# Attention with two heads per bank: when a finished chunk's outputs are gathered and the next chunk's queries loaded

## Chip, cores and metric

One core of a Trainium2 chip runs the whole program. The metric is the device time of one execution in microseconds (us). The engines are TensorE (PE, with its weight loads PEld), VectorE (DVE), ScalarE (ACT), GpSimd (POOL) and SyncE (SP, which here only issues transfers and waits).

## What is computed

The program is two layers, each a recurrent branch times the SiLU of a feed-forward branch, added to the input. The change touches one part of the first layer's feed-forward branch, its self-attention over 2048 tokens with 16 heads of 8 channels:

```
q, k, v = split(x @ wqkv.T + bqkv)            # 2048 tokens, 16 heads, 8 channels each
scores  = q @ k.T / sqrt(8)                    # per head, 2048 x 2048
ctx     = softmax(scores) @ v                  # per head
attn    = concat(ctx) @ wo.T + bo
x       = layernorm(x + attn)                  # then a dense mixture of 8 experts, and so on
```

## The kernel before

Queries are taken in four chunks of 512 tokens (C = 4, CH = 512). A block b is one head h of one chunk qc; blocks run chunk by chunk, 16 to a chunk, 64 in all. A block has four steps. Exact row maxima are subtracted before the exponential, so each block goes through a loop over several engines:

- TensorE computes scores for the maxima (`maxima_half`, L1624), nine steps ahead of the block's other matmuls. VectorE reduces them (`maxima`, L1099), eight reductions of 1024 columns per block.
- GpSimd combines the halves and splits the maxima into three bf16 parts (`split_maxima`, L661 to L669).
- VectorE turns them (`turn`, L1108), after the first step's reductions of the following block.
- SP writes the turned maxima to memory, m_dram (L534), waits for the landing, and reads them back into three rows of the query tile with two transfers (L540). This is `place_maxima`.
- TensorE computes the transposed scores with these rows as an extra contraction (`scores`, L1639), which waits for both reads (semaphore m_rows) at a block's first step. ScalarE takes the exponential (L834), and TensorE multiplies by the values (L1656).

The outputs of two heads share one PSUM bank, which ScalarE copies (L841) and SP stores to o_dram (`store_output`, L547), every second block. A row of ones among the values gives the denominators. When a chunk's eight stores have landed, the four partial sums are gathered: denominators (L556, two transfers of 64 KB) and outputs (L560, two of 512 KB), `gather_outputs`. GpSimd adds up both (`sum_quads`, L677 to L683), VectorE inverts the denominators (L1113, in block 8 of the next chunk), SP sends the inverses round through memory (`spread_inverses`, L565 and L570), and GpSimd multiplies (`scale_sum`, L689).

All engines work through lists written out by hand, in order: an instruction that waits holds up all behind it on its engine. SP's list per block is: place the maxima, keys for a later head (first chunk only), store a pair, and at given blocks gather or spread. SP reaches `gather_outputs` in block 2 of the next chunk, right behind the store of the last pair. GpSimd's list per block is: split the maxima, queries of a later head (first chunk only), in blocks 2 to 8 two transfers with queries of the next chunk (`load_chunk`, L483, 128 KB each, 14 for a chunk), in block 4 `sum_quads`, in block 12 `scale_sum`. TensorE waits for a chunk's loads at the chunk's first maxima (L1618).

Of the kernel before, what the change touches and what calls it, by code (L numbers as in the profile page):

```python
# [15 lines left out]
CH = 512  # L16
C = N // CH
# [3 lines left out]
H = 16  # L21
DH = P // H
PARTS = 3
PAIRS = 7
MROW = PAIRS * DH
KS = MROW + PARTS
GROUP = 64
KEYS = N // 2
VROW = DH + 1
DUO = 3 * VROW  # L30
DUOS = H // 2
VW = 32
QUADS = P // VW
BLOCKS = C * H
# [109 lines left out]
def build(nc, x, mats, cols, rows, b2, gains, pick, tri, minus, w1, w2, w_in, w_out, out):  # L144
    with ExitStack() as ctx:
# [3 lines left out]
        def sem(name):  # L149
            return ctx.enter_context(nc.semaphore(name))  # L150
# [10 lines left out]
        q_all = big[:, 0:H * N // 2].bitcast(BF16).rearrange("p (h n) -> p h n", h=H)  # L161
# [21 lines left out]
        o_parts = [w_bufs] * LATE + [big[:, 6 * N:7 * N].rearrange("p (j n) -> p j n", j=QUADS)]  # L183
# [38 lines left out]
        freed, at = {}, T * P  # L222
# [51 lines left out]
        parts_dram = nc.dram_tensor("parts_dram", [2, PARTS, P, N], BF16, kind="Internal").ap()  # L274
        m_dram = nc.dram_tensor("m_dram", [BLOCKS, P, VW], BF16, kind="Internal").ap()
        o_dram = nc.dram_tensor("o_dram", [C, P, DUOS, CH], F32, kind="Internal").ap()
# [38 lines left out]
        chunk_in = sem("chunk_in")  # L315
# [18 lines left out]
        o_back = sem("o_back")  # L334
# [113 lines left out]
        def block_of(b):  # L448

            return b // H, b % H  # L450
# [9 lines left out]
        def load_queries(eng, h, landed):  # L460

            for g in range(2):
                for a, (at, times) in enumerate(((0, 3), (3, 3), (6, 1))):
                    rows_of = slice(g * GROUP + at * DH, g * GROUP + (at + times) * DH)
                    eng.dma_start(q_all[rows_of, h, FIRST],  # L465
                                  parts_dram[0, a, h * DH:(h + 1) * DH, FIRST].partition_broadcast(times))\
                        .then_inc(landed, 16)

        def load_keys(eng, h, g):

            keys = slice(g * KEYS, (g + 1) * KEYS)
            for at, upto in ((0, 3), (3, 3), (6, 1)):
                rows_of = slice(g * GROUP + at * DH, g * GROUP + (at + upto) * DH)
                eng.dma_start(k_all[rows_of, h, :], parts_dram[1, 0:upto, h * DH:(h + 1) * DH, keys])\
                    .then_inc(k_in[h % 4], 16)

        def load_chunk(eng, qc, p):

            a = (0, 0, 0, 1, 1, 1, 2)[p]
            at = slice(qc * CH, (qc + 1) * CH)  # L480
            for g in range(2):
                rows_of = slice(g * GROUP + p * DH, g * GROUP + (p + 1) * DH)
                eng.dma_start(q_all[rows_of, :, at], parts_dram[0, a, :, at].rearrange("(h d) n -> d h n", h=H))\  # L483
                    .then_inc(chunk_in, 16)

        def load_rows(eng, k, y):

# [6 lines left out]
        def _(sp):  # L494
# [36 lines left out]
            def place_maxima(b):  # L531
                qc, h = block_of(b)
                sp.wait_ge(mt_ready, b + 1)
                sp.dma_start(m_dram[b], m_turned[:, b % 2, :]).then_inc(mt_out, 16)  # L534
                sp.wait_ge(mt_out, 16 * (b + 1))
                if b > 0:
                    sp.wait_ge(m_rows, 32 * b)
                turned = m_dram[b].rearrange("(g a t) j -> a t g j", g=P // 32, t=TC)[0:PARTS]
                for g in range(2):
                    sp.dma_start(q_all[g * GROUP + MROW:g * GROUP + KS, h, qc * CH:(qc + 1) * CH], turned)\  # L540
                        .then_inc(m_rows, 16)

            def store_output(d):
                sp.wait_ge(o_copied, d + 1)
                if d > 0:
                    sp.wait_ge(o_out, 16 * d)
                sp.dma_start(o_dram[d // DUOS, :, d % DUOS, :], o_sum[:, d % 2, :]).then_inc(o_out, 16)  # L547

            def gather_outputs(qc):
                sp.wait_ge(o_out, 16 * DUOS * (qc + 1))  # L550
                if qc > 0:
                    sp.wait_ge(ctx_ready, qc)
                quads = o_dram[qc].rearrange("(j r) g n -> r g j n", r=VW)
                for odd in range(2):
                    at = slice(odd * GROUP, (odd + 1) * GROUP)
                    sp.dma_start(den[at, :, :], quads[odd * VROW + DH].rearrange("g j (s n) -> g s j n", s=8))\  # L556
                        .then_inc(den_back, 16)
                for odd in range(2):
                    at = slice(odd * GROUP, (odd + 1) * GROUP)
                    sp.dma_start(o_parts[qc][at, :, :], quads[odd * VROW:odd * VROW + DH]  # L560
                                 .rearrange("r g j n -> (r g) j n")).then_inc(o_back, 16)

            def spread_inverses(qc):
                sp.wait_ge(den_inv, qc + 1)
                sp.dma_start(inv_dram[qc].rearrange("h (s n) -> (h s) n", s=8), den[:, 0, :]).then_inc(inv_out, 16)  # L565
                sp.wait_ge(inv_out, 16 * (qc + 1))
                sp.wait_ge(parts_sum, qc + 1)
                for odd in range(2):
                    inverses = inv_dram[qc, odd * DUOS:(odd + 1) * DUOS]
                    sp.dma_start(o_parts[qc][odd * GROUP:(odd + 1) * GROUP, 0, :],  # L570
                                 inverses.unsqueeze(0).broadcast_to([DH, DUOS, CH])).then_inc(inv_back, 16)

            for b in range(BLOCKS + 3):
                if b < BLOCKS:
                    place_maxima(b)
                if EARLY + b < H:
                    load_keys(sp, EARLY + b, 0)
                    load_keys(sp, EARLY + b, 1)
                if b >= 3 and (b - 3) % 2 == 1:
                    store_output((b - 3) // 2)  # L580
                    if (b - 3) % H == H - 1:
                        gather_outputs((b - 3) // H)
                if b > H and b % H == 9:
                    spread_inverses(b // H - 1)
                if b == BLOCKS - 1:
                    sp.wait_ge(ctx_ready, LATE)
                    for par in range(2):
                        sp.dma_start(w1_buf[:, par, :], w1[par]).then_inc(w1_in[par], 16)
                        sp.dma_start(w2_buf[:, par, :], w2[par]).then_inc(w2_in[par], 16)
            spread_inverses(C - 1)  # L590

            sp.wait_ge(post_mm, POST_MM.n("G", 0))
# [39 lines left out]
        def _(pool):  # L632
# [17 lines left out]
            def mix_gates(c):  # L650

                at = slice(c * CH, (c + 1) * CH)
                pool.wait_ge(gates_set, 2 * (c + 1))
                ch.step(nc.gpsimd.tensor_tensor(sT[:, at], sT[:, at], sig_h[:, at], ALU.add))
                nc.gpsimd.tensor_tensor(sT[:, at], sT[:, at], gate_z[:, at], ALU.mult).then_inc(gru_mix, 1)
# [13 lines left out]
                nc.gpsimd.tensor_tensor(m_cols[:, 2 * TC:3 * TC], m_rest[:, :], m_cols[:, TC:2 * TC], ALU.subtract)\  # L669
                    .then_inc(mp_ready, 1)  # L670

            def sum_quads(qc):

                at = slice(qc * CH, (qc + 1) * CH)
                pool.wait_ge(den_back, 32 * (qc + 1))
                for j in range(1, QUADS - 1):
                    ch.step(nc.gpsimd.tensor_tensor(den[:, 0, :], den[:, 0, :], den[:, j, :], ALU.add))  # L677
                nc.gpsimd.tensor_tensor(den[:, 0, :], den[:, 0, :], den[:, QUADS - 1, :], ALU.add).then_inc(den_sum, 1)
                pool.wait_ge(o_back, 32 * (qc + 1))
                parts = o_parts[qc]  # L680
                ch.step(nc.gpsimd.tensor_tensor(ctxT[:, at], parts[:, 0, :], parts[:, 1, :], ALU.add))
                ch.step(nc.gpsimd.tensor_tensor(ctxT[:, at], ctxT[:, at], parts[:, 2, :], ALU.add))
                nc.gpsimd.tensor_tensor(ctxT[:, at], ctxT[:, at], parts[:, 3, :], ALU.add).then_inc(parts_sum, 1)  # L683
# [13 lines left out]
            for b in range(BLOCKS):  # L697
                split_maxima(b)
                if b == 0:
                    mix_gates(2)  # L700
                    mix_gates(3)
                    pool.wait_ge(gru_mix, C)
                    pool.wait_ge(q_parts_out, 16 * PARTS)
                if EARLY + b < H:
                    load_queries(pool, EARLY + b, q_in[(EARLY + b) % 4])
                qc, h = block_of(b)
                if qc + 1 < C and 2 <= h < 2 + PAIRS:
                    load_chunk(pool, qc + 1, h - 2)
                if b > H and b % H == 4:
                    sum_quads(b // H - 1)  # L710
                if b > H and b % H == 12:
                    scale_sum(b // H - 1)
            nc.gpsimd.memset(gate_parts[:, :, :], 0.0).then_inc(parts_clear, 1)
            sum_quads(C - 1)
            scale_sum(C - 1)

# [1367 lines left out]
```

## Time and profile before

| | |
|---|---|
| median of 3 executions | 1161.65 us (1159.8 to 1163.22) |
| profiled execution | 1157.29 us, its span 1155.5 us |
| TensorE busy | 1068.1 us, 92% of the span |
| VectorE busy | 895.3 us, 77% |
| ScalarE busy | 814.0 us, 70% |
| GpSimd busy | 338.9 us, 29% |
| granted clock, mean | 0.966 |

Attention lies between about 70 and 690 us of the span. Busy shares are means over stages with different limits, so the time of one stage is to be read from its own stretch. "Idle before" of a group of instructions is the time in which its engine stood still ahead of it, with what ended most of that.

### The profile page before, as it was taken

The numbers are of one execution on the slowest core, as the hardware profiler recorded it, in microseconds if no ns is written. First come the engines' busy times: TensorE is split into PE (matmuls) and PEld (weight loads), VectorE is DVE, ScalarE is ACT, GpSimd is POOL, SyncE is SP. The second block draws the span as 40 slices with busy tenths as digits, with TensorE's granted clock in tenths as the row PEclk, the third lists the DMA queues.
The fourth block names the chain that finished last, engine by engine and source line by source line (L and its number), as shares of the span: only waits on it lengthen the run. The fifth ranks groups of instructions, "written<-read, shape, count | busy, mean of one in ns | idle before, by whom it ended". The sixth has DMA issues, their size and how long they took to land.

```text
span 1155.5 us, 23333 instructions
## 1 busy us (share of the span) xinstructions
PE 1068.1 (92%) x8385; PEld 456.9 (40%) x8385; DVE 895.3 (77%) x1413; ACT 814.0 (70%) x1484; POOL 338.9 (29%) x790
## 2 busy tenths in 40 slices
PE   5979999979999989999999999999999989899990
PEld 2412222212222212222222354444444454799990
DVE  3689999979999979999999954433334879756565
ACT  2669999969999979999999855433334566255553
POOL 1377653243222342222322201000000001556762
PEclk9879999989999989999999999999999979999995
DMA  3313321051100322100200026000000001567764
GB/s 116 138 37 79 81 59 41 12 89 35 36 21 22 66 44 40 31 13 24 50 22 23 21 76 249 19 19 19 18 18 18 19 19 43 160 192 241 235 189 125
DMA packets 61062, 79.73 MB, mean 69 GB/s; under 512 B 28226, under 2 KB 39466, under 8 KB 60434
## 3 DMA queue, kind: packets, MB, share of 16 engines
q1 hardware_dynamic: 47986, 62.55, 18.7%
q0 software_dynamic: 10208, 13.45, 5.0%
q10 hardware_dynamic: 2758, 2.28, 0.7%
q8 instruction: 67, 1.10, 0.4%
q14 instruction: 43, 0.35, 0.1%
HBM read 60.83 MB, written 17.37 MB: 68 GB/s over the span
## 4 chain that ended last, share of the span: by engine, by line
PE 59%; DVE 25%; DMA 6%; ACT 4%; issue 3%; POOL 2%; SPq 1%; ACTq 0%; DVEq 0%; POOLq 0%
DVE mx L1099 21%; PE PS L1656 12%; PE PS L1793 9%; PE PS L1783 9%; PE PS L1639 7%; PE PS L1986 7%; PE PS L1624 4%; PE PS L1996 3%; DMA m_dram<-m_turned 2%; PE PS L1552 1%; PE PS L1558 1%; DMA big<-m_dram 1%; ACT ctx_sb L834 1%; ACT xnT L834 1%; POOL late L720 1%
## 5 line engine op out<-in xcount | busy, mean ns | idle before, releaser
L1099 DVE TENSOR_REDUCE mx<-PS 128x1 f32<-128x1024 f32 x512 | 585.3, 1210 | 19.2 <-PE PS L1624 18.8
L1639 PE MATMUL PS<-big 59*128 59x512 bf16 x1024 | 209.8, 392 | 12.3 <-DMA big<-m_dram 12.3
L1624 PE MATMUL PS<-big 56*128 56x512 bf16 x1024 | 203.3, 385 | 9.0 <-DVE mx L1099 8.6
L834 ACT ACTIVATE xnT<-PS 128x512 f32<-128x512 f32 x340 | 182.1, 596 | 21.7 <-PE PS L1639 13.0
L834 ACT ACTIVATE xn<-PS 128x512 f32<-128x512 f32 x340 | 182.1, 596 | 19.7 <-PE PS L1639 11.0
L834 ACT ACTIVATE ctx_sb<-PS 128x512 f32<-128x512 f32 x344 | 184.1, 597 | 13.8 <-PE PS L1639 5.1
L661 POOL TENSOR_SCALAR m_top<-mx 128x1 f32<-128x1 f32 x256 | 72.4, 287 | 359.8 <-DVE mx L1099 359.2
L1229 DVE TENSOR_TENSOR ctx_sb<-big,PS 128x512 f32<-128x512 f32 x128 | 87.8, 687 | 115.5 <-PE PS L1793 70.4
L886 ACT ACTIVATE big<-PS,col_sb 128x512 f32<-128x512 f32 x128 | 87.8, 687 | 123.2 <-PE PS L1783 113.1
L720 POOL DMA_INDIRECT late<-xn_dram,gate_p x47 | 54.5, 1160 | 309.0 <-DVE gate_p L1430 271.2
L1639 PEld LDWEIGHTS PS<-big 59*128 59x128 bf16 x1024 | 55.4, 93 | 225.0 <-ACT xn L834 61.4
L1793 PE MATMUL PS<-ctx_sb,w_bufs 128*128 128x512 f32 x256 | 131.8, 596 | 1.3 <-DVE ctx_sb L1229 1.3
L1783 PE MATMUL PS<-big,w_bufs 128*128 128x512 f32 x256 | 131.8, 597 | 0.1
L1656 PE MATMUL PS<-ctx_sb,v_cols 128*32 128x256 f32 x1376 | 111.2, 396 | 3.9 <-ACT o_sum L841 3.9
L1656 PE MATMUL PS<-xn,v_cols 128*32 128x256 f32 x1360 | 109.3, 394 | 3.9 <-ACT o_sum L841 3.9
L1656 PE MATMUL PS<-xnT,v_cols 128*32 128x256 f32 x1360 | 108.7, 391 | 3.9 <-ACT o_sum L841 3.9
L1986 PE MATMUL PS<-big 128*128 128x128 f32 x752 | 92.0, 275 | 2.7 <-ACT big L988 1.3
L1986 PEld LDWEIGHTS PS<-big 128*128 128x128 f32 x752 | 87.7, 192 | 3.5 <-issue 3.5
L1793 PEld LDWEIGHTS PS<-ctx_sb,w_bufs 128*128 128x128 f32 x256 | 48.5, 191 | 64.0 <-issue 58.1
L1783 PEld LDWEIGHTS PS<-big,w_bufs 128*128 128x128 f32 x256 | 48.2, 191 | 53.4 <-issue 51.8
L465 POOL DMA_DIRECT2D big<-parts_dram x90 | 51.7, 609 | 39.5 <-DMA parts_dram<-big 39.2
L994 ACT ACTIVATE v_cols<-PS 128x512 f32<-128x512 f32 x47 | 28.1, 597 | 49.8 <-PE PS L1986 49.7
(252 smaller groups left out, 1044.9 us busy)
## 6 DMA issues: line engine op xcount, KB each, us to landing
big<-in_w_in SPq DMA_DIRECT2D x47, 512.0 KB, 4.6
o_dram<-o_sum SPq DMA_DIRECT2D x32, 256.0 KB, 2.0
big<-parts_dram POOLq DMA_DIRECT2D x42, 128.0 KB, 4.6
w_bufs<-in_w SPq DMA_DIRECT2D x16, 256.0 KB, 2.7
big<-in_w_out SPq DMA_DIRECT2D x2, 2048.0 KB, 12.6
w_bufs<-o_dram SPq DMA_DIRECT2D x6, 512.0 KB, 7.1
big<-parts_dram SPq DMA_DIRECT2D x62, 48.0 KB
big<-m_dram SPq DMA_DIRECT2D x128, 3.0 KB
```

Of the source, the lines that this page charges most:

```text
L661: ch.did(nc.gpsimd.tensor_scalar(m_top[:, u:u + 1], mx[:, b % 2, 2 * u:2 * u + 1], mx[:, b % 2, 2 * u + 1:2 * u + 2], None, ALU.max))
L720: pool.indirect_dma_start(xt[:, n % XT, :], None, xn_dram[:, :], bass.IndirectOffsetOnAxis(ap=token[:, n:n + 1], axis=0))\
L834: nc.scalar.activation(probs[i % SLOTS][:, r, :], PS[:, SB + n % SLOTS, :], ACT.Exp, scale=DH ** -0.5).then_inc(exp_done, 1)
L886: nc.scalar.activation(h_relu[:, f % 2, :], PS[:, HB + f % 2, :], ACT.Relu, bias=col_sb[:, bass.ds(COLS["b1"][0] + e * FT + f, 1)]).then_i ...
L1099: v.tensor_reduce(mx[:, b % 2, 2 * u + half:2 * u + half + 1], PS[:, MB + 2 * half:MB + 2 * half + 2, :].rearrange("p b n -> p (b n)"), AX ...
L1229: v.tensor_tensor(h_wt[:, f, :], h_relu[:, f % 2, :], PS[:, PB + slot, :], ALU.mult)\
L1624: mm = pe.matmul(PS[:, MB + 2 * half + k, :], q_all[rows_of, h, t * P:(t + 1) * P], k_all[rows_of, h, half * CH:(half + 1) * CH], start=Tr ...
L1639: pe.matmul(PS[:, SB + n % SLOTS, :], k_all[rows_of, h, at:at + P], q_all[rows_of, h, qc * CH:(qc + 1) * CH], start=True, stop=True).then_ ...
L1656: mm = pe.matmul(PS[VW * r:VW * (r + 1), PVB, at], v_cols[:, v_at:v_at + VW], probs[i % SLOTS][:, r, at], start=(odd == 0 and s == 0 and h ...
L1783: pe.matmul(PS[:, HB + f % 2, :], w1_buf[:, par, f * P:(f + 1) * P], x1T[:, c * CH:(c + 1) * CH], start=True, stop=True).then_inc(h_mm, 1)
L1793: pe.matmul(PS[:, c, :], w2_buf[:, par, f * P:(f + 1) * P], h_wt[:, f, :], start=(isinstance(e, int) and e == 0 and f == 0), stop=last and ...
L1986: mm = pe.matmul(PS[:, b + n % 2, f:f + P], w_ring[:, n % W_RING, w + f:w + f + P], xtT[:, n % 4, :], start=True, stop=True)
```

## The change

The queries of the next chunk are loaded one transfer at a time, over blocks 1 to 14 instead of two at a time over blocks 2 to 8. `gather_outputs` is split: the denominators are gathered in block 3, and the outputs quarter by quarter, two transfers of 128 KB in each of blocks 4 to 7, so that ten transfers take the place of four. The inverses are spread in block 11 instead of 9. On GpSimd `sum_quads` is split as well: denominators are added in block 5, outputs in block 9 and the product is taken in block 13 (before: 4, 4 and 12). Behind the last chunk the same ten transfers follow one another.

```diff
-        def load_chunk(eng, qc, p):
+        def load_chunk(eng, qc, p, g):
             a = (0, 0, 0, 1, 1, 1, 2)[p]
             at = slice(qc * CH, (qc + 1) * CH)
-            for g in range(2):
-                rows_of = slice(g * GROUP + p * DH, g * GROUP + (p + 1) * DH)
-                eng.dma_start(q_all[rows_of, :, at], parts_dram[0, a, :, at].rearrange("(h d) n -> d h n", h=H))\
-                    .then_inc(chunk_in, 16)
+            rows_of = slice(g * GROUP + p * DH, g * GROUP + (p + 1) * DH)
+            eng.dma_start(q_all[rows_of, :, at], parts_dram[0, a, :, at].rearrange("(h d) n -> d h n", h=H))\
+                .then_inc(chunk_in, 16)
...
-            def gather_outputs(qc):
+            def gather_denominators(qc):
                 sp.wait_ge(o_out, 16 * DUOS * (qc + 1))
                 if qc > 0:
                     sp.wait_ge(ctx_ready, qc)
...
+            def gather_quad(qc, j):
                 for odd in range(2):
-                    at = slice(odd * GROUP, (odd + 1) * GROUP)
-                    sp.dma_start(o_parts[qc][at, :, :], quads[odd * VROW:odd * VROW + DH]
-                                 .rearrange("r g j n -> (r g) j n")).then_inc(o_back, 16)
+                    rows_of = slice(j * VW + odd * VROW, j * VW + odd * VROW + DH)
+                    sp.dma_start(o_parts[qc][odd * GROUP:(odd + 1) * GROUP, j, :],
+                                 o_dram[qc, rows_of].rearrange("r g n -> (r g) n")).then_inc(o_back, 16)
...
                     store_output((b - 3) // 2)
-                    if (b - 3) % H == H - 1:
-                        gather_outputs((b - 3) // H)
-                if b > H and b % H == 9:
-                    spread_inverses(b // H - 1)
+                if H < b < BLOCKS:
+                    if b % H == 3:
+                        gather_denominators(b // H - 1)
+                    elif 4 <= b % H < 4 + QUADS:
+                        gather_quad(b // H - 1, b % H - 4)
+                    elif b % H == 11:
+                        spread_inverses(b // H - 1)
...
+            gather_denominators(C - 1)
+            for j in range(QUADS):
+                gather_quad(C - 1, j)
             spread_inverses(C - 1)
...
-            def sum_quads(qc):
-
-                at = slice(qc * CH, (qc + 1) * CH)
+            def sum_denominators(qc):
+
                 pool.wait_ge(den_back, 32 * (qc + 1))
...
-                pool.wait_ge(o_back, 32 * (qc + 1))
+
+            def sum_quads(qc):
+
+                at = slice(qc * CH, (qc + 1) * CH)
+                pool.wait_ge(o_back, 32 * QUADS * (qc + 1))
...
-                if qc + 1 < C and 2 <= h < 2 + PAIRS:
-                    load_chunk(pool, qc + 1, h - 2)
-                if b > H and b % H == 4:
+                if qc + 1 < C and 1 <= h < 1 + 2 * PAIRS:
+                    load_chunk(pool, qc + 1, (h - 1) // 2, (h - 1) % 2)
+                if b > H and b % H == 5:
+                    sum_denominators(b // H - 1)
+                if b > H and b % H == 9:
                     sum_quads(b // H - 1)
-                if b > H and b % H == 12:
+                if b > H and b % H == 13:
                     scale_sum(b // H - 1)
             nc.gpsimd.memset(gate_parts[:, :, :], 0.0).then_inc(parts_clear, 1)
+            sum_denominators(C - 1)
             sum_quads(C - 1)
             scale_sum(C - 1)
```

## Rows read from the trace of the kernel before

**Rows 1.** Costliest groups: busy us, mean ns | idle before, what ended it.

```profile
L1099 DVE TENSOR_REDUCE mx<-PS 128x1 f32<-128x1024 f32 x512 | 585.3, 1210 | 19.2 <-PE PS L1624 18.8
L1639 PE MATMUL PS<-big 59*128 59x512 bf16 x1024 | 209.8, 392 | 12.3 <-DMA big<-m_dram 12.3
...
L661 POOL TENSOR_SCALAR m_top<-mx 128x1 f32<-128x1 f32 x256 | 72.4, 287 | 359.8 <-DVE mx L1099 359.2
```

**Rows 2.** Windows, 250 to 260 us: busy time by engine, clock, DMA share, GB/s.

```profile
250.00:260.00 10.00, 4.63 (x28) 0.80 (x28) 2.45 (x2) 2.17 (x4) 5.07 (x8) 0.52 0.25 54
```

**Rows 3.** Timeline of VectorE, transpositions of maxima: start us, us, what.

```profile
230.92 0.20 DVE L1108 STREAM_TRANSPOSE m_turned<-m_cols 128x32 bf16<-128x32 bf16 x1
...
240.06 0.20 DVE L1108 STREAM_TRANSPOSE m_turned<-m_cols 128x32 bf16<-128x32 bf16 x1
...
304.65 0.20 DVE L1108 STREAM_TRANSPOSE m_turned<-m_cols 128x32 bf16<-128x32 bf16 x1
...
387.19 0.20 DVE L1108 STREAM_TRANSPOSE m_turned<-m_cols 128x32 bf16<-128x32 bf16 x1
...
458.97 0.20 DVE L1108 STREAM_TRANSPOSE m_turned<-m_cols 128x32 bf16<-128x32 bf16 x1
...
541.50 0.20 DVE L1108 STREAM_TRANSPOSE m_turned<-m_cols 128x32 bf16<-128x32 bf16 x1
...
606.10 0.20 DVE L1108 STREAM_TRANSPOSE m_turned<-m_cols 128x32 bf16<-128x32 bf16 x1
```

**Rows 4.** Timeline of SP's queue, 231 to 253 us: start, us to issue, what.

```profile
231.15 0.32 SPq L534 DMA_DIRECT2D m_dram<-m_turned  x1
235.68 1.45 SPq L540 DMA_DIRECT2D big<-m_dram  x2
237.24 0.37 SPq L547 DMA_DIRECT2D o_dram<-o_sum  x1
239.30 2.73 SPq L556 DMA_DIRECT2D den<-o_dram  x2
242.08 1.28 SPq L560 DMA_DIRECT2D w_bufs<-o_dram  x2
243.40 0.60 SPq L534 DMA_DIRECT2D m_dram<-m_turned  x1
252.50 1.51 SPq L540 DMA_DIRECT2D big<-m_dram  x2
```

**Rows 5.** TensorE's timeline at 255 us, and its waits from 375 to 420 us.

```profile
255.37 0.61 PE L1639 MATMUL PS<-big 59*128 59x512 bf16 x2 [6.76 <-DMA big<-m_dram]
...
PE PS L1639 <- DMA big<-m_dram: 5.4, 1, 5.4
```

**Rows 6.** Timelines: a GpSimd load, a plain block's maxima on SP, chunk 3's gather.

```profile
230.12 1.32 POOL L483 DMA_DIRECT2D big<-parts_dram  x2
...
221.92 0.33 SPq L534 DMA_DIRECT2D m_dram<-m_turned  x1
223.34 1.45 SPq L540 DMA_DIRECT2D big<-m_dram  x2
...
550.87 0.33 SPq L534 DMA_DIRECT2D m_dram<-m_turned  x1
556.11 1.50 SPq L540 DMA_DIRECT2D big<-m_dram  x2
```

**Rows 7.** DMA issues: queue, count, KB each, median us from issue to landing.

```profile
big<-parts_dram POOLq DMA_DIRECT2D x42, 128.0 KB, 4.6
...
w_bufs<-o_dram SPq DMA_DIRECT2D x6, 512.0 KB, 7.1
...
den<-o_dram SPq DMA_DIRECT2D x8, 64.0 KB, 4.7
```

**Rows 8.** Timelines behind the last chunk: GpSimd's product, TensorE's use of it.

```profile
705.92 1.27 POOL L689 TENSOR_TENSOR tmpT<-tmpT,big 128x512 f32<-128x512 f32 x1 [4.66 <-DMA big<-inv_dram]
...
709.87 1.06 PE L1689 MATMUL PS<-mat_sb,tmpT 128*128 128x128 f32 x8
```

## The prediction

> **What bounds the kernel now.** I read the page's costliest groups first. VectorE's row maxima (L1099) are the largest: 512 reductions, 585.3 us, and before them VectorE sat idle for only 19.2 us, 18.8 of them until TensorE had delivered scores for maxima (L1624). TensorE's score matmuls (L1639) sat idle for 12.3 us, all of it until the DMA big<-m_dram, the row maxima on their way back into the query tile [rows 1]. So attention runs at VectorE's pace, except where that small DMA is late. Which places these are, the waits of TensorE tell: one of 6.76 us before 255.37 us, one of 5.4 us in the stretch 375 to 420 us [rows 5]. In 250 to 260 us VectorE worked 2.45 of 10 us, and TensorE's granted clock was 0.52, the lower of its two levels (1.2 of 2.4 GHz): it had stood still before [rows 2].
>
> What one such place costs, the transpositions on VectorE tell, one per block (a block is one head of one chunk of 512 queries). Seven blocks from the end of the maxima of block 2 of a chunk take 304.65 - 230.92 = 73.73 us in chunk 1, 458.97 - 387.19 = 71.78 in chunk 2, 606.10 - 541.50 = 64.60 in chunk 3 [rows 3]. The third has no wait (9.23 a block); the first two lose **9.13** and **7.18** us, **16.3** together, the wait itself and the slow restart behind it.
>
> Why the DMA is late, SP's instructions around the first place show [rows 4]. SP writes block 18's maxima at 231.15 and starts their two reads at 235.68; at 237.24 it stores an output pair, waits 2.06 us for its landing, issues the two denominator gathers from 239.30 (2.73 us) and the two output gathers from 242.08 (1.28 us). Only then, at 243.40, does it write block 19's maxima, whose transposition began at 240.06 [rows 3]: 3.34 us instead of 231.15 - 230.92 = 0.23. That write then needs 9.10 us to the reads at 252.50; in a plain block it needs 223.34 - 221.92 = 1.42 [rows 6]. It stands behind 1.15 MB of gathers on SP's queue and beside GpSimd's loads of the next chunk's queries.
>
> **How much lateness is free.** Block 19's scores were due at 255.37 - 6.76 = 248.61 [rows 5], 8.55 us after the transposition. Of this 0.23 goes to the issue and 255.37 - 252.50 = 2.87 from the first read's issue to TensorE. So the write may take 8.55 - 0.23 - 2.87 = **5.45 us** without anybody waiting. Beside two chunk loads (issued at 230.12, [rows 6]) it took 235.68 - 231.15 = 4.53. Behind the whole gather but with no load, in chunk 3, it took 556.11 - 550.87 = 5.24 [rows 6], and nothing waited. Only gather and loads together pass 5.45.
>
> **The change, part by part.**
> *The gathers leave block 2.* Both stalls go: -16.3 us. TensorE, VectorE and ScalarE do the same instructions as before.
> *Denominators in block 3.* The last store was issued a block (9.23 us) earlier and lands in 2.06, so SP no longer waits for it. Their issue takes up to 2.73 us; with 0.23 + 4.53 for the maxima's write and 1.45 for the two reads SP is free 8.9 us after the transposition, before the next at 9.23. They land in 4.7 us [rows 7], at some 12 by that; the next write goes out at 9.46, could be held up for some 3 us and so be 4.53 + 3 - 5.45 = 2 late, or by nothing if they land as quickly as a store. Between 0 and 2 us per place; I take 0, because their issue no longer meets a load that is just going out, as it did at 239.30.
> *Two output gathers of 128 KB in each of blocks 4 to 7.* Issue 1.28 us for two [rows 4], behind the write, the reads and, in every other block, a store (some 0.4): SP is free by 0.23 + 4.53 + 1.45 + 0.4 + 1.28 = 7.9 of 9.23. What the next write loses behind them: 1152 KB held it for 5.24 - 1.42 = 3.8 us, so 256 KB some 0.85 us (estimate in proportion); least 0. Beside a load that makes 4.53 + 0.85 = 5.38, just inside 5.45. Cost 0; with nothing to spare, which the second rival prices.
> *Chunk loads, one in each of blocks 1 to 14 instead of two in each of blocks 2 to 8.* The same 42 loads on GpSimd. What one load alone does to the write no row shows: between 1.42 and 4.53 us. I count with 4.53, so that nothing rests on a gain here. Blocks 9 to 14 get this delay anew; 5.45 covers it. The Trainium skill ("DMA: Bandwidth & Descriptors", on why a DMA increments its semaphore by 16) says that a transfer spreads over as many of the 16 engines as divides its slowest dimension: a load of 8 partitions would fill 8 engines for as long as two loads fill 16. By that the write beside one load takes the 4.53, not about 3.0; the sum has the 4.53 already.
> *The last load, in block 14.* A load goes out 230.92 - 230.12 = 0.8 us before its block's transposition, so TensorE wants the next chunk's first tile 0.8 + 9.23 less some three reductions of 1.2 us = 6.4 us after it. Loads land in 4.6 us (median, [rows 7]). Cost 0, and 1 us for each us beyond 6.4 at three chunk starts.
> *Inverses in block 11 instead of 9.* They now lie beside loads: write 4.76, reads to 6.2, inverses out and landed (about 1.9) 8.1, two broadcasts to 9.4: SP is just free for block 12's write, which then goes beside a load and 256 KB of broadcast, 4.53 + 0.85, perhaps a little more. Between 0 and 1 us at each of two places; I take **+0.5** together.
> *GpSimd's sums, moved.* Four operations on 128x512 at 1.27 us [rows 8] and three small ones: the same work, further apart and after the data. Its 359.8 us of idle time before the maxima [rows 1] hides them. Were they late, VectorE's next transposition would be.
> *The last chunk.* Eight output gathers instead of two: 6 more issues, 3.8 us. Each is a quarter of the size and lands sooner than the 7.1 us [rows 7]; if no sooner, the sum is 3.8 us late. GpSimd's last product ended at 707.19, TensorE came to it at 709.87 [rows 8]: 2.7 us to spare. Between 0 and 1.1; I take 0.
>
> **Sum.** -16.3 + 0.5 = -15.8 us: 1141.5 against the profiled execution's 1157.29 (span 1155.5 and 1.8 around it). That execution lies 4.4 us under the median of 1161.65; I take the same difference from the median: **1145.9 us**. If the 4.4 us are longer stalls in the other executions, they go too, and it is 1141.5.
>
> **The rivals.**
> *Half comes back.* Near the two chunk borders with loads, six blocks each (behind the denominators, four output gathers, the inverses) have the write at the edge of 5.45. If it lands at 6.1, 0.65 us late, TensorE waits 12 x 0.65 = 7.8 us: 1161.65 - 16.3 + 7.8 = 1153.2. For it: 5.38 against 5.45. Against it: SP has issued all of it 1.5 us before the next write, and one load may cost less than two.
> *No gain.* The loads alone might have made the write late, and the gather lay there by chance: 1161.65, since the loads remain. Against it: two loads alone, 4.53, no wait; and the longest write is the one behind the gathers.
> *Slower: small transfers drain one after the other.* If a 128 KB gather needs the 4.6 us of a 128 KB load [rows 7] and the second waits for the first, a pair issued from 6.6 holds the queue until 15.8; the next write, out at 9.46, lands at 17.2, 7.8 us after its issue and 2.3 late. In 4 blocks of 3 chunks: 27.6 us, and 1161.65 - 16.3 + 27.6 = 1173. It turns the sign from 5.45 + 16.3 / 12 = 6.8 us of landing on. Against it: 512 KB gathers land in 7.1 us two at a time, not in four times 4.6. The Trainium skill speaks for this rival (same page, Bandwidth: batch to 1 MiB or more, with about 2.0 us fixed per DMA): by its figures eight transfers of 128 KB cost some 18 us in turn, two of 512 KB some 6 (estimate); no row here shows a 128 KB gather.
>
> **How the numbers follow.** Forecast 0.76, half back 0.15, no gain 0.04, slower 0.05. About 0.3% (3.5 us) is what a measurement can tell from no change. Faster 0.76 + 0.15 = 0.91, same 0.04, slower 0.05. The range goes from 1139 (the longer stalls of the other executions gone, and no cost of the inverses) to 1154 (the half case).
>
> **What would show it.** TensorE's score matmuls wait for big<-m_dram no longer than about 1 us in all; seven blocks from block 2 take about 64.6 us in all three chunks; VectorE is busy through both old holes, with the clock at 1.0; the longest write of maxima is under 5.5 us. A wait of TensorE behind blocks 3 to 7 or 11 shows the half case; writes of 7 us or more behind each pair the slower one; a wait of L1624 for the chunk load at a chunk's start, or of the product at the end, the two costs that I put at nothing.

## The result and the profile after

The changed kernel takes **1143.93 us** (median of 5 runs, 1142.66 to 1146.17) against 1161.65, a ratio of 0.9854 (95% interval 0.9837 to 0.9871): 17.7 us less, where 15.8 were forecast. In a later set of runs it took 1145.14 against 1159.76, a ratio of 0.9873 (0.9855 to 0.9891).

The costliest groups of the profile's page after, the lines that answer to [rows 1] (busy us, mean ns of one | idle before, what ended most of it; the line numbers moved by 13):

```profile
L1112 DVE TENSOR_REDUCE mx<-PS 128x1 f32<-128x1024 f32 x512 | 584.8, 1210 | 4.7 <-PE PS L1637 4.6
...
L1652 PE MATMUL PS<-big 59*128 59x512 bf16 x1024 | 208.8, 390 | 0.0
```

TensorE's score matmuls (now L1652) wait for nothing any more in this execution, where they stood idle for 12.3 us on big<-m_dram; VectorE's maxima lost 4.7 us of idle time instead of 19.2, and they have as much work as before. The window that held the first hole, to be read beside [rows 2] (PE, PEld, DVE, ACT, POOL busy, clock, DMA share, GB/s):

```profile
250.00:260.00 10.00, 10.00 (x110) 2.56 (x108) 10.00 (x12) 9.48 (x18) 3.23 (x12) 1.00 0.28 69
```

VectorE is busy for all of it, and the granted clock stays at its upper level. The transpositions on VectorE, as in [rows 3], the first six lines from the same seven blocks of chunks 1, 2 and 3, the last that of block 63:

```profile
231.99 0.20 DVE L1121 STREAM_TRANSPOSE m_turned<-m_cols 128x32 bf16<-128x32 bf16 x1
...
296.59 0.20 DVE L1121 STREAM_TRANSPOSE m_turned<-m_cols 128x32 bf16<-128x32 bf16 x1
...
388.28 0.20 DVE L1121 STREAM_TRANSPOSE m_turned<-m_cols 128x32 bf16<-128x32 bf16 x1
...
452.88 0.20 DVE L1121 STREAM_TRANSPOSE m_turned<-m_cols 128x32 bf16<-128x32 bf16 x1
...
526.27 0.20 DVE L1121 STREAM_TRANSPOSE m_turned<-m_cols 128x32 bf16<-128x32 bf16 x1
...
590.88 0.20 DVE L1121 STREAM_TRANSPOSE m_turned<-m_cols 128x32 bf16<-128x32 bf16 x1
...
645.17 0.21 DVE L1121 STREAM_TRANSPOSE m_turned<-m_cols 128x32 bf16<-128x32 bf16 x1 [1.52 <-POOL m_cols L676]
```

Seven blocks take 64.60, 64.60 and 64.61 us, in all three chunks what only chunk 3 took before. From block 18 to block 63 it is 645.17 - 231.99 = 413.18 us; in the kernel before the same two transpositions lie 429.46 us apart. That is the 16.3 us, to the tenth. This stretch of 45 blocks is the measure for the experiments below, called the long stretch.

SP's queue after, the answer to [rows 4] (start us, us to issue, what): block 19 with the denominators behind its reads, block 20 with the first quarter of the outputs, and the write of block 21; then the inverses of block 43 and the next write; then, in chunk 3 where no load runs, the write behind a quarter.

```profile
241.36 0.32 SPq L533 DMA_DIRECT2D m_dram<-m_turned  x1
245.02 1.45 SPq L539 DMA_DIRECT2D big<-m_dram  x2
246.52 1.34 SPq L555 DMA_DIRECT2D den<-o_dram  x2
250.59 0.32 SPq L533 DMA_DIRECT2D m_dram<-m_turned  x1
254.40 1.49 SPq L539 DMA_DIRECT2D big<-m_dram  x2
...
256.41 1.17 SPq L561 DMA_DIRECT2D w_bufs<-o_dram  x2
259.73 0.33 SPq L533 DMA_DIRECT2D m_dram<-m_turned  x1
263.53 1.52 SPq L539 DMA_DIRECT2D big<-m_dram  x2
...
467.52 0.43 SPq L566 DMA_DIRECT2D inv_dram<-den  x1
469.06 1.30 SPq L571 DMA_DIRECT2D w_bufs<-inv_dram  x2
471.40 0.33 SPq L533 DMA_DIRECT2D m_dram<-m_turned  x1
476.41 1.51 SPq L539 DMA_DIRECT2D big<-m_dram  x2
...
554.02 0.33 SPq L533 DMA_DIRECT2D m_dram<-m_turned  x1
555.44 1.52 SPq L539 DMA_DIRECT2D big<-m_dram  x2
```

From a write of the maxima to the reads behind it is the write's landing: 3.66 us in block 19, 3.81 behind the denominators, 3.80 behind the first quarter, 5.01 behind the inverses, the longest of this execution. None reaches the 5.45 us that are free. Without a load it is 1.42 behind a quarter, as in a plain block; behind the denominators of chunk 3 it is 3.09 here, and 1.42 when the same kernel ran once more (last experiment).

The profiled execution is only 11.1 us shorter than the profiled one before (1146.17, span 1144.4, against 1157.29). The long stretch has its 16.3 us; 1.1 are lost ahead of it (block 18 is transposed at 231.99 instead of 230.92) and 4.1 behind attention, where 499.2 us follow the last transposition instead of 495.1. The last section comes back to this.

### The profile page after: what moved, and what is told of

Read it like the earlier page. It is cut to its first block, busy times and chain, and to the rows that moved or that the text cites. A ratio compares the mean times of both kernels' runs of the same rounds, so it can differ in the third digit from the quotient of the medians.

```text
span 1144.4 us, 23357 instructions
## 1 busy us (share of the span) xinstructions
PE 1068.1 (93%) x8385; PEld 460.0 (40%) x8385; DVE 895.1 (78%) x1413; ACT 813.9 (71%) x1484; POOL 337.9 (30%) x790
## 4 chain that ended last, share of the span: by engine, by line
PE 83%; ACT 7%; DVE 3%; issue 2%; DMA 2%; POOL 1%; SPq 0%; ACTq 0%; DVEq 0%; POOLq 0%
PE PS L1669 23%; PE PS L1652 13%; PE PS L1806 10%; PE PS L1796 9%; PE PS L1637 8%; PE PS L1999 8%; PE PS L2009 3%; ACT xn L847 1%; ACT ctx_sb L847 1%; ACT xnT L847 1%; ACT o_sum L854 1%; DVE mx L1112 1%; PE PS L1565 1%; PE PS L1955 1%; PE PS L1571 1%
## 5 line engine op out<-in xcount | busy, mean ns | idle before, releaser
L1652 PE MATMUL PS<-big 59*128 59x512 bf16 x1024 | 208.8, 390 | 0.0
L847 ACT ACTIVATE xn<-PS 128x512 f32<-128x512 f32 x340 | 182.1, 597 | 12.1 <-PE PS L1652 3.1
L1652 PEld LDWEIGHTS PS<-big 59*128 59x128 bf16 x1024 | 55.4, 93 | 211.3 <-ACT ctx_sb L847 60.9
L1999 PE MATMUL PS<-big 128*128 128x128 f32 x752 | 94.7, 280 | 2.3 <-ACT big L1001 1.2
L1999 PEld LDWEIGHTS PS<-big 128*128 128x128 f32 x752 | 90.2, 196 | 3.4 <-issue 3.4
L1469 DVE TENSOR_TENSOR v_cols<-v_cols,PS 128x512 f32<-128x512 f32 x47 | 32.1, 682 | 41.1 <-ACT v_cols L1007 38.8
```

The costliest lines, as they stand in the source:

```text
L847: nc.scalar.activation(probs[i % SLOTS][:, r, :], PS[:, SB + n % SLOTS, :], ACT.Exp, scale=DH ** -0.5).then_inc(exp_done, 1)
L1652: pe.matmul(PS[:, SB + n % SLOTS, :], k_all[rows_of, h, at:at + P], q_all[rows_of, h, qc * CH:(qc + 1) * CH], start=True, stop=True).then_ ...
L1999: mm = pe.matmul(PS[:, b + n % 2, f:f + P], w_ring[:, n % W_RING, w + f:w + f + P], xtT[:, n % 4, :], start=True, stop=True)
```

## The experiments

Theory A was the prediction's: TensorE waits when the write of the maxima takes over 5.45 us, and only the whole gather on SP's queue with loads of the next chunk beside it gets there. The rivals: the pairs of loads alone (B), the gather alone (C), the size of the transfers (D). Four kernels ran beside the kernel before (median 1159.6, 29 runs).

**The gather split, the loads in pairs as before.**

```diff
-                if qc + 1 < C and 1 <= h < 1 + 2 * PAIRS:
-                    load_chunk(pool, qc + 1, (h - 1) // 2, (h - 1) % 2)
+                if qc + 1 < C and 2 <= h < 2 + PAIRS:
+                    load_chunk(pool, qc + 1, h - 2, 0)
+                    load_chunk(pool, qc + 1, h - 2, 1)
```

> The gather split as in the changed kernel, the chunk loads in pairs over blocks 2 to 8 as before. Theory A (the stall needs the whole gather on SP's queue together with the loads): the write of the maxima takes about 4.5 us in the blocks with two loads, also behind the quarter gathers, so TensorE does not wait for it, and the time is that of the changed kernel, 1142 to 1147 us. Theory B (pairs of loads make the write late, single loads are what helps): the two stalls come back, 1155 to 1162 us.

Measured: 1144.58 us, ratio 0.9866 (0.9839 to 0.9892), long stretch 413.04 us. SP's queue in blocks 20 and 21, behind the denominators and the first quarter, with two loads beside each:

```profile
250.24 0.32 SPq L533 DMA_DIRECT2D m_dram<-m_turned  x1
254.62 1.49 SPq L539 DMA_DIRECT2D big<-m_dram  x2
...
259.38 0.33 SPq L533 DMA_DIRECT2D m_dram<-m_turned  x1
264.17 1.52 SPq L539 DMA_DIRECT2D big<-m_dram  x2
```

The writes take 4.38 and 4.79 us, and the longest of this run 5.13 (block 38): less room than in most blocks of the changed kernel, but still inside 5.45, and TensorE waits for none. As far as the medians tell, the split of the gather is the whole gain. Theory B falls.

**The loads singly, the gather as before.** (`load_chunk` itself is edited as in the changed kernel.)

```diff
-                if qc + 1 < C and 2 <= h < 2 + PAIRS:
-                    load_chunk(pool, qc + 1, h - 2)
+                if qc + 1 < C and 1 <= h < 1 + 2 * PAIRS:
+                    load_chunk(pool, qc + 1, (h - 1) // 2, (h - 1) % 2)
```

> The gather as before, whole and in block 2; the chunk loads one at a time over blocks 1 to 14. Theory A: SP comes to block 19's write 0.7 to 2 us late and the write takes about 5.2 + 2.3 = 7.5 us behind the gather and beside one load (5.24 without a load, 3.8 - 1.4 for the load), so TensorE waits 3 to 4 us at each of two borders, 4 to 5.5 us lost with the restart: 1153 to 1157 us. Theory B: no stall, 1142 to 1147 us.

Measured: 1158.23 us, ratio 0.9995 (0.9975 to 1.0014): no difference, less gain than theory A gave it. SP's queue around the gather, and then TensorE's row for the wait behind it:

```profile
241.22 1.35 SPq L555 DMA_DIRECT2D den<-o_dram  x2
242.61 2.12 SPq L559 DMA_DIRECT2D w_bufs<-o_dram  x2
244.77 0.60 SPq L533 DMA_DIRECT2D m_dram<-m_turned  x1
252.19 1.51 SPq L539 DMA_DIRECT2D big<-m_dram  x2
```

```profile
255.99 0.61 PE L1638 MATMUL PS<-big 59*128 59x512 bf16 x2 [4.63 <-DMA big<-m_dram]
```

The write takes 7.42 us, as worked out, but the waits are 4.63 and 4.61 us instead of 3 to 4. The reads are late too: TensorE starts 255.99 - 252.19 = 3.80 us after they are issued, not 2.87. Two waits of 0.9 us come with it in blocks 26 and 42: the old list has the inverses just ahead, in block 9 of a chunk, and a load now lies beside them (writes of 5.85 and 5.83 us). The long stretch is 428.23 us, 1.2 less than before. One load beside the gather is nearly as bad as two.

**The gather as before, the loads in pairs behind it.**

```diff
-                if qc + 1 < C and 2 <= h < 2 + PAIRS:
-                    load_chunk(pool, qc + 1, h - 2)
+                if qc + 1 < C and 8 <= h < 8 + PAIRS:
+                    load_chunk(pool, qc + 1, h - 8)
```

> The gather as before, whole and in block 2; the chunk loads still in pairs, but in blocks 8 to 14, so that none lies beside the gather. Theory A: all three borders look like that of chunk 3 before: the write behind the gather takes about 5.2 us, nobody waits, 1142 to 1147 us, as good as the changed kernel with none of its split. Theory C (1.15 MB on SP's queue is too much by itself, chunk 3 was luck): 1155 us and more.

Measured: 1159.55 us, ratio 0.9994 (0.9974 to 1.0015), which by its time alone would speak for theory C. TensorE's waits say something else; the four windows are 220 to 270 us and 375 to 420 (the gathers), 300 to 330 and 420 to 480 (the inverses). Columns: us in total, times, longest.

```profile
PE PS L1639 <- DMA big<-m_dram: 0.9, 1, 0.9
...
PE PS L1639 <- DMA big<-m_dram: 0.8, 1, 0.8
...
PE PS L1639 <- DMA big<-m_dram: 2.5, 1, 2.5
...
PE PS L1639 <- DMA big<-m_dram: 4.5, 1, 4.5
```

The large waits behind the gather are gone, and new ones stand behind the inverses, which now have pairs of loads beside them. SP's queue there:

```profile
456.07 0.43 SPq L565 DMA_DIRECT2D inv_dram<-den  x1
457.63 1.29 SPq L570 DMA_DIRECT2D w_bufs<-inv_dram  x2
459.30 0.32 SPq L534 DMA_DIRECT2D m_dram<-m_turned  x1
466.85 1.50 SPq L540 DMA_DIRECT2D big<-m_dram  x2
```

Behind only 256 KB of broadcasts and beside two loads the write takes 7.55 us, and TensorE starts 4.94 us after the reads are issued (at 471.79). So the kernel moved the collision and did not remove it. Its long stretch is 425.02 us, 4.4 less than before, in the one profiled execution; the medians do not show even that, and why not stays open. The trial was badly placed; the fifth kernel mends it.

**Ten transfers, all in block 2.** (GpSimd's wait for the outputs counts eight of them instead of two.)

```diff
-                for odd in range(2):
-                    at = slice(odd * GROUP, (odd + 1) * GROUP)
-                    sp.dma_start(o_parts[qc][at, :, :], quads[odd * VROW:odd * VROW + DH]
-                                 .rearrange("r g j n -> (r g) j n")).then_inc(o_back, 16)
+                for j in range(QUADS):
+                    for odd in range(2):
+                        rows_of = slice(j * VW + odd * VROW, j * VW + odd * VROW + DH)
+                        sp.dma_start(o_parts[qc][odd * GROUP:(odd + 1) * GROUP, j, :],
+                                     o_dram[qc, rows_of].rearrange("r g n -> (r g) n")).then_inc(o_back, 16)
```

> Ten transfers instead of four, but all of them in block 2 as before; the loads in pairs in blocks 2 to 8 as before. Theory A (when the bytes are on the queue decides, not the size of a transfer): SP issues for 3.8 us longer, the same bytes stand ahead of the write, the two stalls stay or grow by up to 2 us each, and chunk 3's write is 0 to 1 us late: 1161 to 1167 us. Theory D (smaller transfers let the small write through): 1142 to 1150 us.

Measured: 1157.82 us, ratio 0.9975 (0.9956 to 0.9995), 3 us under the lower end of what A gave it, and the first wait has come down by no more than 1.2 us:

```profile
242.91 5.09 SPq L561 DMA_DIRECT2D w_bufs<-o_dram  x8
248.04 0.58 SPq L534 DMA_DIRECT2D m_dram<-m_turned  x1
251.79 1.53 SPq L540 DMA_DIRECT2D big<-m_dram  x2
```

```profile
255.38 0.61 PE L1640 MATMUL PS<-big 59*128 59x512 bf16 x2 [5.54 <-DMA big<-m_dram]
```

SP issues eight transfers for 5.09 us, while the first are already running, so that the write behind them goes out late but lands in 3.75 us. The waits are 5.5 and 5.3 us instead of 6.76 and 5.4, the long stretch 427.89 us. By the trace's landings the last of the eight is in at 251.6 us and the write at 251.8; in the kernel before the last gather was in at 252.1 and the write at 252.5. So the write comes in right behind the gathers in both, and what it gains in landing SP's longer issue takes away. The ratio leaves a gain of some 0.2%, far from the 1.3 to 1.5% of the changed kernel: theory D falls.

Four more kernels ran in the later set (kernel before: 1159.76 us, 13 runs).

**The gather as before, the pairs of loads away from gather and inverses.**

```diff
-                if qc + 1 < C and 2 <= h < 2 + PAIRS:
-                    load_chunk(pool, qc + 1, h - 2)
+                if qc + 1 < C and h in (4, 5, 6, 7, 12, 13, 14):
+                    load_chunk(pool, qc + 1, (4, 5, 6, 7, 12, 13, 14).index(h))
```

> The gather as before, whole and in block 2; the chunk loads in pairs in blocks 4 to 7 and 12 to 14, so that they lie beside neither the gather (block 2 and 3) nor the inverses (blocks 9 and 10), where the run with pairs in blocks 8 to 14 had its two large waits of 2.5 and 4.5 us. Theory A (the lateness of the write adds up from what stands ahead of it and what lies beside it): waits of 0.8 to 0.9 us at two borders as in that run and no others, 45 blocks from block 18 in 414.5 to 416 us (before 429.46, changed kernel 413.18), 1144 to 1149 us. Theory C (the whole gather is too much by itself): waits of several us at the borders stay, 1155 us and more.

Measured: 1147.7 us, ratio 0.989 (0.9871 to 0.9909). TensorE's waits for this DMA from 100 to 680 us, and the write behind the first gather:

```profile
PE PS L1639 <- DMA big<-m_dram: 1.4, 2, 0.8
```

```profile
243.48 0.33 SPq L534 DMA_DIRECT2D m_dram<-m_turned  x1
249.75 1.51 SPq L540 DMA_DIRECT2D big<-m_dram  x2
```

The whole gather with nothing beside it holds the write for 6.27 us, 0.82 more than 5.45, and the wait behind it is 0.8 us, the longer of the two. The other, 0.5 us, lies in chunk 0, where no gather runs; at the second border the write took 5.71 us, and TensorE stood for 0.4 us, which the profile puts down to ScalarE. The long stretch is 414.48 us. With the old gather and only the loads in other blocks, 15.0 of the 16.3 us are had (12.1 of 14.6 by this set's medians): theory C, as put on record with waits of several us, falls, and A is left.

**Two and four copies ahead of the write**, in 14 blocks of the last chunk of the changed kernel (here two; the memory and the semaphore for the copies are left out):

```diff
                 sp.wait_ge(mt_ready, b + 1)
+                if LATE * H < b < BLOCKS - 1:
+                    for k in range(2):
+                        sp.dma_start(idle_dram[2 * b + k], m_turned[:, b % 2, :]).then_inc(idle_out, 16)
+                        sp.wait_ge(idle_out, 16 * (2 * (b - LATE * H - 1) + k + 1))
                 sp.dma_start(m_dram[b], m_turned[:, b % 2, :]).then_inc(mt_out, 16)
```

> The changed kernel; in 14 blocks of the last chunk (where there are no loads) SP first copies the turned maxima twice to a place that nothing reads, waiting for each landing, and only then writes them: the write is made 2 x 1.5 = 3 us later. If some 4.0 us of lateness are free in each block (8.55 between transposition and need, less 4.5 that the plain way takes), nothing or one small wait behind the denominators comes of it: within 2 us of the changed kernel, 1142 to 1147 us. If there is no such reserve, 14 x 3 = 42 us: 1185 us.

> As with two copies, but four: 6 us later, 1.9 us past the free 4.0. TensorE then waits in nearly every block of the last chunk or in every second one (the order of the maxima runs two blocks ahead, so that a late block also gives the next one more time): 14 x 0.93 = 13 us by the second, 14 x 1.9 = 26 by the first; with SP's own list longer than 9.2 us in the gather blocks up to 6 more: 1157 to 1176 us. If the reserve is larger than 6 us, 1142 to 1147 us.

Measured: two copies 1144.82 us, ratio 0.9872 (0.9857 to 0.9886), the time of the changed kernel in the same set (1145.14); its longest wait, 1.3 us, is in the block behind the denominators. Four copies: 1179.32 us, ratio 1.0167 (1.0143 to 1.0191), above the 1157 to 1176 expected. TensorE's rows with the waits, from 580 to 660 us:

```profile
589.76 0.61 PE L1658 MATMUL PS<-big 59*128 59x512 bf16 x2 [3.76 <-DMA big<-m_dram]
...
613.57 0.39 PE L1658 MATMUL PS<-big 59*128 59x512 bf16 x2 [3.19 <-DMA big<-m_dram]
...
635.35 0.39 PE L1658 MATMUL PS<-big 59*128 59x512 bf16 x2 [1.86 <-DMA big<-m_dram]
...
658.33 0.39 PE L1658 MATMUL PS<-big 59*128 59x512 bf16 x2 [3.08 <-DMA big<-m_dram]
```

Three us of lateness in every block cost next to nothing, six cost 34 us (1179.32 against 1145.14): the reserve is there, and it lies between the two, as the 4.0 has it. The waits lie some 23 us apart, one in every second block, as the two blocks of lead would have it; but three of these four are over 3 us instead of 1.9, so that the size that I had taken for this pattern (13 us) was wrong. The long stretch grew to 445.82 us, 32.6 more than without copies, with some 20 us of waits for this DMA in it. SP's own list has a part in this: the writes go out 5.9 us after their transpositions at best, and up to 9.7 us. How the rest divides between it and the slow restart was not taken apart.

**The changed kernel once more.**

> The changed kernel once more, beside the others on one chip: 1142 to 1147 us, and again no wait of TensorE for the maxima's rows between block 1 and the end of attention. If the 11.1 us between the two profiled executions (instead of 16.3) were a cost of the change outside attention, the time behind attention is again some 4 us longer than in the kernel before; if they come of the clock, which was lower there in that execution, it is shorter in this one.

Measured: 1145.14 us, ratio 0.9873; long stretch 413.65 us; one wait for this DMA, behind the write of block 44, which follows the inverses:

```profile
471.65 0.32 SPq L533 DMA_DIRECT2D m_dram<-m_turned  x1
477.09 1.51 SPq L539 DMA_DIRECT2D big<-m_dram  x2
...
PE PS L1652 <- DMA big<-m_dram: 0.4, 1, 0.4
```

The write took 5.44 us, where it took 5.01 in the first execution. The two runs with copies have the same list up to this block: there it took 5.94 and 5.88 us, with waits of 0.9 and 0.7. So "no wait" was wrong in three of four executions.

Behind the last transposition came 499.1 us again, not less, which by the expectation would speak for a cost of the change there. The last section sets the other runs beside it.

## Why the prediction held, and which of its steps missed

**The bound and the place.** Both holes were the write of the maxima behind the gather, and both went. Of the forecast terms, -16.3 us for the stalls was measured as 16.3 in the long stretch. Of the first wait of 6.76 us, the write's 9.10 against 5.45 is 3.65, and SP's late start (3.34 against 0.23) the other 3.11.

**The free 5.45 us** fits the place that it was read from: in block 3 of a chunk 5.34 us brought no wait (third kernel, chunk 3) and 6.27 one of 0.8. It is not the whole account, as SP's start and the reads count as well: the 7.42 us of the second kernel brought 4.63 of wait, of which 1.97 are the write's, 1.7 SP's (its write went out 1.95 us after the transposition) and 0.9 the reads'. Nor is it the same for every block, as the prediction took it: behind the inverses TensorE comes for the rows 8.20 to 8.28 us after the transposition instead of 8.55, which leaves 5.1 to 5.2, and 5.44 already cost 0.4.

**"Only gather and loads together pass 5.45"** holds for waits that matter. By itself the gather lands on both sides of the edge: 5.24 in chunk 3 before [rows 6], 6.27 in the fifth kernel. What the sentence left out is that the inverses pass it too, with two loads beside them (7.55) or with one (5.85 in the second kernel, 5.94 in the one with two copies).

**The single load** was counted at 4.53 us, with 3.0 as the alternative; it is about 3.7 (3.4 to 3.9 in chunks 1 and 2 of the first execution, with nothing else beside it). From what the Trainium skill says of the engines that a DMA spreads over ("DMA: Bandwidth & Descriptors", why a DMA increments its semaphore by 16) the prediction had worked out that one load of 8 partitions holds the write as long as two. The runs do not bear that out in full: two took 4.1 to 4.9 in the kernel before.

**A quarter gather holds the next write by 0.85 us**: wrong, it is 0. It lands in 2.7 us (median of 24) and is over by the time the next write goes out. For the same reason the half-back and the slower rival did not come. The 18 us in turn, an estimate from the fixed 2.0 us per DMA that the Trainium skill ("DMA: Bandwidth & Descriptors", Anatomy of one DMA) gives for transfers that GpSimd issues, do not arise here: SP issued the eight gathers of the last chunk within 5.09 us, and they ran beside one another.

**The denominators** were taken at 0 with up to 2 us possible. They cost nothing: they land in 2.4 us (median of 8), before the next write goes out. The 3.09 us of the write behind them in chunk 3 are not shown to be theirs: they had been in for 3 us when it went out, and in the repeat it took 1.42.

**The inverses** were to cost 0.5 us, which is about what they do. In the first execution they cost nothing (5.01 us), but that was luck, with 5.1 to 5.2 free there; the three later ones of this list waited 0.4, 0.9 and 0.7 us in block 44, and the long stretch of the repeat is 0.5 us longer. That this is the tightest place was right, as the waits of 0.9 us (one load, block 9) and 2.5 and 4.5 us (two loads) in the second and third kernel show too.

**The last load and GpSimd's moved sums** were taken at 0 and cost nothing: between 200 and 650 us TensorE's score matmuls for the maxima never wait for a chunk load, and the transpositions wait for GpSimd once, 1.5 us in block 63, as in the kernel before.

**The end** was taken at 0, with a worst case of 1.1 us. GpSimd's last product and TensorE's use of it, to be set beside [rows 8], each from its engine's timeline:

```profile
690.08 1.27 POOL L699 TENSOR_TENSOR tmpT<-tmpT,big 128x512 f32<-128x512 f32 x1 [4.52 <-DMA big<-inv_dram]
```

```profile
694.65 1.06 PE L1702 MATMUL PS<-mat_sb,tmpT 128*128 128x128 f32 x8
```

The spare time grew from 2.7 to 694.65 - 691.35 = 3.3 us: from the first of them to GpSimd's sum eight small gathers take 681.60 - 674.43 = 7.2 us, two large ones took 7.7.

**The size.** The sum missed the timed gain by 1.9 us (15.8 against 17.7); in the later set, where the gain is 14.6, it is 1.2 too much. Both lie within what the medians tell.

## What to carry to other kernels

When a small transfer closes a loop between engines, work out for each place how late it may be (need minus start minus the plain way) and sum the late start, what stands ahead of it on its queue and what runs beside it; that number, not the bytes moved, says which large transfers must keep apart. Spreading a large transfer over the blocks is one way, moving the other one elsewhere is nearly as good (15.0 of 16.3 us here), while cutting it smaller in the same place is neither. A run that gains nothing may have moved the collision: read its waits before dropping the theory.

## What was not expected

A wait costs more than its length: 6.76 and 5.4 us of waiting cost 9.13 and 7.18 us of the chunk, since TensorE comes back at the lower clock. Behind the first wait (columns as in [rows 2]):

```profile
255.37:258.00 2.63, 2.63 (x16) 0.46 (x16) 1.22 (x1) 1.10 (x3) 0.97 (x2) 0.50 0.03 5
258.00:262.00 4.00, 4.00 (x34) 0.81 (x32) 2.75 (x3) 2.69 (x6) 0.28 (x1) 0.66 0.18 68
```

At the full clock these 6.63 us would have been some 2.7 shorter (estimate: 2.63 x 0.50 + 4.00 x 0.34), and 9.13 - 6.76 = 2.4 were lost.

The time behind attention differs by up to 5 us between profiled executions of kernels that are alike there. With the old gather it was 495.1, 496.8, 497.6, 494.9 and 500.2 us (the kernel before and the second to fifth experiment told here), with the split one 499.2, 499.1 and 498.1, and 496.3 and 500.3 with two and four copies. Up to TensorE's use of the last product the two kernels agree (49.5 us from the last transposition in both), so the difference arises later; in the 80 us that begin 260 us behind the last transposition the granted clock was 0.91 before and 0.85 after. The two groups overlap; whether the change has any part in the 1 to 2 us between their means stays open.
